# Order of two ScalarE jobs in the last stage of a metaformer layer: transposed copies and normalising

## The chip, the cores and the metric

The kernel runs on one core of one Trainium2 chip. The metric is the device time of one execution in microseconds; the time of a kernel is the median of its runs. One further execution was recorded by the profiler, and all rows below are from that one.

## What is computed

The input `x` is a grid of 384 × 384 tokens with 128 channels each. A gated convolution block comes first, then a mixture-of-experts block:

```
xn = layer_norm(layer_norm(x))
left, right = (xn @ Wl + bl) * sigmoid(xn @ Wlg + blg), the same with Wr
out_gate = sigmoid(xn @ Wog + bog)
out = einsum('bkjd,bkid->bijd', left, right) / n
x = x + (layer_norm(out) * out_gate) @ Wo + bo
t = layer_norm(x)                       # per token
logits = t @ gate_w.T + gate_b          # 64 experts
probs = softmax(logits, over all tokens)
each expert takes its 8 best tokens, pools them, runs a two-layer network
its output is added back to those 8 tokens
```

## The kernel before, in words

The engines run programs of their own and meet at semaphores. The tokens are cut into 144 steps (`STEPS`) of 1024 tokens, a step into two halves `h` of 512, a half into four tiles of 128 tokens. There are three stages and a tail. Stage 1 normalises the input and computes left, right and gate for each step; stage 2 runs over the 128 channels and multiplies left and right; both store their results in DRAM. Stage 3 runs over the 144 steps again: it ends the convolution block, writes the sum to the output, normalises each token and computes the expert logits with their maxima. The tail picks the tokens and runs the experts.

The change is in stage 3 on ScalarE (`stage3`, lines 942 to 953). Buffers there are double: the parity `b` of a step picks one. Each engine has a loop body that is written out by hand, with jobs of several steps in one pass. In the pass of step s the jobs, in order, are:

- SP (lines 553 to 564) asks for the statistics rows of s+3, the mixed and gate rows of s+2 (`load_mixed`, L526 and L527, once the gate product of step s is done), stores the result of s−1 (L545), and asks for the `x` rows of s+1 (L537).
- TensorE (lines 1431 to 1440): the outer products of s+1 (L1401), the projection of s (L1410, L1411), the logits of s−3 (L1428), the transposes of s−2 (L1420).
- VectorE (lines 1175 to 1188): the weighted sum of s+1 (L1127), the statistics of s−1 (L1157), the residual of s for its first half (L1138), maximum and its place in the logits of s−3 (L1167, L1173), and a small residual sum of s for the first tile of the second half (`add_rest`, L1146).
- GpSimd (lines 727 to 739): a column copy for s+1 (L694), the gate product of s+1 for both halves (L699), the variances of s−1 (L717), every other step a copy of the maxima (L709, L710), the reciprocal root of s−1 (`scales`, L725), and the rest of the residual sum of s (`residual_rest`, L705).
- ScalarE: negated maximum of s−4 (L904), scaling of the projection's second half of s (`scale_rest`, four instructions, L921), exponentials of s−4 (L911), normalising of s−1 (`normalise`, eight instructions, L939), copies of the transposed tiles of s−2 (`copy_transposed`, two instructions, L930).

What waits for what, around the two ScalarE jobs: normalising of step n waits for the root of n on GpSimd (`s_n3`) and for the transposes of n−2, which read the same buffer `ys` (`s_t3`). It signals `s_y3` after each half; the transposes of n wait for it, and so do VectorE's residual and ScalarE's scaling of step n+2, which write the buffer `summed` that normalising reads. The copies of step n wait for the transposes of n, a half at a time (`s_t3`), and for the logits of n−2 (`s_l3`); they write `yt` and signal `s_p3`. TensorE's logits of n wait for `s_p3` of n, and its transposes of n for the copies of n−1, which read the same PSUM banks.

Round these two jobs the other signals are: the weighted sum of n waits for the loaded rows of n and signals the gate product; the gate product of n releases the projection of n and the loads of n+2; the maximum of n waits for the logits of n; the scaling of n releases VectorE's and GpSimd's parts of the second half's residual sum.

The program at the end of this section prints the function that the change touches and its caller.

Of the kernel before, what the change touches and what calls it, by code (L numbers as in the profile page):

```python
# [46 lines left out]
def shifted(i, b, k):  # L47

    return i + (b + k) // 2, (b + k) % 2


def in_range(i, b, k, steps):

    return not isinstance(i, int) or 0 <= 2 * i + b + k < steps


def mark(per_step, step, k):


    return per_step * (step + 2) + k  # L60
# [54 lines left out]
def build(nc, x, norm_a, norm_b, Wl, bl, Wr, br, Wlg, blg, Wrg, brg, Wog, bog, on_a, on_b, Wo, bo,  # L115
          gate_w, gate_b, weight1, weight2, out):
    STEPS, DIM = x.shape[0], x.shape[3]
# [24 lines left out]
    with ExitStack() as ctx:  # L142
# [659 lines left out]
        def _(act):  # L802
# [97 lines left out]
            def negate_max(i, b):  # L900
                s = 2 * i + b
                act.wait_ge(s_m3, mark(2, s, 1))
                act.wait_ge(s_e3, mark(1, s - 1, 1))
                nc.scalar.activation(negmax[:, b], mx[:, b, 0:1], ACT.Copy, scale=-1.0).then_inc(s_k3, 1)  # L904

            def exponentials(i, b):
                s = 2 * i + b
                act.wait_ge(s_m3, mark(2, s, 2))
                act.wait_ge(s_k3, mark(1, s, 1))
                act.wait_ge(s_e3, mark(1, s - 1, 1))  # L910
                nc.scalar.activation(expo[:, :], ps[6 + b][:, :], ACT.Exp, bias=negmax[:, b],  # L911
                                     accum_out=csum[:, bass.ds(s, 1)]).then_inc(s_e3, 1)

            def scale_rest(i, b):
                s = 2 * i + b
                act.wait_ge(s_rc, mark(1, s, 1))
                act.wait_ge(s_ost[b], 16 * i)
                act.wait_ge(s_y3, mark(2, s - 2, 2))
                act.wait_ge(s_z3, mark(2, s, 2))
                for c in range(TILES):  # L920
                    last = nc.scalar.activation(summed[:, b, 1, c], ps[3][:, c * P:(c + 1) * P], ACT.Copy,  # L921
                                                scale=rcol[:, b, TILES + c:TILES + c + 1])
                last.then_inc(s_zr, 1)

            def copy_transposed(i, b):
                s = 2 * i + b
                act.wait_ge(s_l3, mark(2, s - 2, 2))
                for h in range(2):
                    act.wait_ge(s_t3, mark(2, s, h + 1))
                    nc.scalar.copy(yt[:, b, h], ps[4 + h][:, :]).then_inc(s_p3, 1)  # L930

            def normalise(i, b):
                s = 2 * i + b
                act.wait_ge(s_n3, mark(1, s, 1))
                act.wait_ge(s_t3, mark(2, s - 2, 2))
                for h in range(2):
                    for c in range(TILES):
                        k = TILES * h + c
                        last = nc.scalar.activation(ys[:, b, h, c], summed[:, b, h, c], ACT.Copy, scale=rs[:, b, k:k + 1])  # L939
                    last.then_inc(s_y3, 1)  # L940

            def stage3(i):
                for b in range(2):
                    if in_range(i, b, -4, STEPS):
                        negate_max(*shifted(i, b, -4))
                    if in_range(i, b, 0, STEPS):
                        scale_rest(i, b)
                    if in_range(i, b, -4, STEPS):
                        exponentials(*shifted(i, b, -4))
                    if in_range(i, b, -1, STEPS):  # L950
                        normalise(*shifted(i, b, -1))
                    if in_range(i, b, -2, STEPS):
                        copy_transposed(*shifted(i, b, -2))

            pairs(act, STEPS, stage3, drain=2, lead=3)


# [563 lines left out]
```

## Time and profile before

| | us |
|---|---|
| median of 3 runs | 2871.52 |
| lowest and highest of them | 2870.32, 2882.18 |
| profiled execution, its time | 2869.07 |
| profiled execution, span from first to last instruction | 2867.3 |

The time is what counts; the span is the part of it that the trace covers. Busy shares on the profile's page are shares of the span. In the span, stage 3 lies from about 1870 to 2760 us; the tail follows. In a timeline a row can stand for several like instructions in a row (x2, x8); its second number is the time from the first's start to the last's end, and a number in square brackets is how long the engine was idle just before, with what ended it.

### The profile page before, as it was taken

The numbers are of one execution on the slowest core, as the hardware profiler recorded it, in microseconds if no ns is written. First come the engines' busy times: TensorE is split into PE (matmuls) and PEld (weight loads), VectorE is DVE, ScalarE is ACT, GpSimd is POOL, SyncE is SP. The second block draws the span as 40 slices with busy tenths as digits, with TensorE's granted clock in tenths as the row PEclk, the third lists the DMA queues.
The fourth block names the chain that finished last, engine by engine and source line by source line (L and its number), as shares of the span: only waits on it lengthen the run. The fifth ranks groups of instructions, "written<-read, shape, count | busy, mean of one in ns | idle before, by whom it ended". The sixth has DMA issues, their size and how long they took to land. (4 is left out here: it accounts for less than half of the span.)

```text
span 2867.3 us, 65804 instructions
## 1 busy us (share of the span) xinstructions
PE 2604.6 (91%) x15074; PEld 2142.3 (75%) x15074; DVE 2393.0 (83%) x4702; ACT 2264.0 (79%) x4430; POOL 1818.6 (63%) x1935
## 2 busy tenths in 40 slices
PE   7999999999999999899999999589989999999945
PEld 6888888888888887888888889566666666666623
DVE  6777777777777776899999999978898888888972
ACT  6888888888888887788888877668888888888840
POOL 7888888888888888000000000179999999999941
PEclk9999999999999999999999999889999999999977
DMA  5777777777777776999999999689999999999997
GB/s 190 272 272 270 268 264 272 272 270 268 264 272 272 270 267 246 322 332 338 329 329 339 331 324 330 243 321 351 352 345 352 347 350 352 352 350 346 353 342 237
DMA packets 280205, 872.96 MB, mean 304 GB/s; under 512 B 28286, under 2 KB 80656, under 8 KB 280176
## 3 DMA queue, kind: packets, MB, share of 16 engines
q1 hardware_dynamic: 276640, 871.37, 83.7%
q10 hardware_dynamic: 2896, 0.70, 0.1%
q0 software_dynamic: 640, 0.54, 0.1%
q8 instruction: 14, 0.23, 0.0%
q14 instruction: 15, 0.12, 0.0%
HBM read 492.97 MB, written 379.52 MB: 304 GB/s over the span
## 5 line engine op out<-in xcount | busy, mean ns | idle before, releaser
L1342 PE MATMUL banks<-x_parts,w_parts 128*128 128x512 f32 x4320 | 1068.5, 399 | 3.4 <-POOL x_parts L637 3.4
L1342 PEld LDWEIGHTS banks<-x_parts,w_parts 128*128 128x128 f32 x4320 | 791.9, 189 | 165.6 <-POOL x_parts L637 3.8
L1377 PE MATMUL banks<-left_parts,right_parts 128*128 128x384 f32 x3456 | 630.0, 340 | 60.2 <-ACT arena L874 52.0
L1377 PEld LDWEIGHTS banks<-left_parts,right_parts 128*128 128x128 f32 x3456 | 602.9, 190 | 87.1 <-issue 82.2
L1020 DVE SCALAR_TENSOR_TENSOR arena<-banks,cols,arena 128x512 f32<-128x512 f32 x576 | 406.5, 747 | 248.1 <-ACT arena L839 243.2
L939 ACT ACTIVATE work<-arena,rs 128x128 f32<-128x128 f32 x1152 | 352.6, 389 | 134.3 <-POOL rs L725 134.3
L686 POOL DMA_DIRECT2D coef<-yt x3 | 1.5, 515 | 688.5 <-DVE yt L1071 688.5
L1410 PE MATMUL banks<-wo_sb,arena 128*128 128x128 f32 x2304 | 394.8, 300 | 2.1 <-DVE arena L1138 2.1
L699 POOL TENSOR_TENSOR arena<-arena,work 128x512 f32<-128x512 f32 x288 | 360.2, 1271 | 54.2 <-DVE arena L1127 54.1
L1410 PEld LDWEIGHTS banks<-wo_sb,arena 128*128 128x128 f32 x2304 | 362.2, 193 | 35.6 <-POOL arena L699 2.9
L637 POOL TENSOR_TENSOR x_parts<-xn,x_parts 128x512 fp32r<-128x512 f32 x288 | 372.0, 1292 | 6.6 <-ACT x_parts L827 6.6
L631 POOL TENSOR_SCALAR arena<-arena,bn,rs 128x128 f32<-128x128 f32 x432 | 366.1, 856 | 0.5 <-POOL rs L624 0.5
L624 POOL TENSOR_TENSOR rs<-vv,mhalf 128x8 f32<-128x8 f32 x144 | 239.1, 1660 | 165.1 <-DVE vv L1003 165.1
L845 ACT ACTIVATE arena<-banks,cols 128x512 f32<-128x512 f32 x288 | 198.5, 689 | 180.9 <-PE banks L1342 180.9
L1428 PE MATMUL banks<-yt,gate_t 128*64 128x512 f32 x576 | 214.5, 615 | 83.9 <-ACT yt L930 80.7
L1010 DVE TENSOR_SCALAR arena<-arena,bn,rs 128x128 f32<-128x128 f32 x720 | 260.0, 439 | 5.7 <-POOL rs L624 5.4
L1411 PE MATMUL banks<-coef,statrow 128*128 128x128 bf16 x1152 | 253.4, 220 | 0.0
L725 POOL TENSOR_TENSOR rs<-vv,mhalf 128x8 f32<-128x8 f32 x144 | 237.3, 1648 | 20.1 <-POOL vv L717 19.5
L856 ACT CAST right_parts<-arena 128x1152 fp32r<-128x1152 f32 x128 | 148.6, 1161 | 114.2 <-DMA arena<-right_d 95.7
L827 ACT ACTIVATE xn<-banks,cols 128x512 f32<-128x512 f32 x288 | 224.3, 779 | 2.0 <-PE banks L1331 2.0
L827 ACT ACTIVATE x_parts<-banks,cols 128x512 fp32r<-128x512 f32 x288 | 222.6, 773 | 0.0
L1000 DVE BATCH_NORM_STATS2 bn<-arena 128x6 f32<-128x256 f32 x576 | 207.4, 421 | 6.3 <-DMA arena<-in_x_dram 6.3
(209 smaller groups left out, 4196.8 us busy)
## 6 DMA issues: line engine op xcount, KB each, us to landing
arena<-in_x_dram SPq DMA_DIRECT2D x144, 512.0 KB, 3.4
left_d<-arena SPq DMA_DIRECT2D x144, 512.0 KB, 2.6
right_d<-arena SPq DMA_DIRECT2D x144, 512.0 KB, 3.4
gate_d<-arena SPq DMA_DIRECT2D x144, 512.0 KB, 4.2
arena<-right_d SPq DMA_DIRECT2D x128, 576.0 KB, 5.7
arena<-left_d SPq DMA_DIRECT2D x128, 576.0 KB, 6.7
mixed_d<-arena SPq DMA_DIRECT2D x128, 576.0 KB, 4.3
work<-mixed_d SPq DMA_DIRECT2D x144, 512.0 KB, 4.7
```

The costliest lines, as they stand in the source:

```text
L624: nc.gpsimd.tensor_tensor(rs[:, b], vv[:, b], mhalf[:, 0:2 * TILES], ALU.pow).then_inc(s_rstd, 1)
L631: last = nc.gpsimd.tensor_scalar(xhat[:, b, t], xin[:, b, t], mean_of(b, t), rs[:, b, t:t + 1], ALU.subtract, ALU.mult)
L637: nc.gpsimd.tensor_tensor(x_parts[:, LO, b, c], xn[:, b, c], x_parts[:, HI, b, c], ALU.subtract).then_inc(s_lo, 1)
L699: nc.gpsimd.tensor_tensor(gated[:, b, h], gated[:, b, h], gt[:, b, h], ALU.mult).then_inc(s_g3, 1)
L827: last = nc.scalar.activation(dst, ps[c][:, :], ACT.Identity, bias=cols[:, B_COL:B_COL + 1], scale=cols[:, A_COL:A_COL + 1])
L939: last = nc.scalar.activation(ys[:, b, h, c], summed[:, b, h, c], ACT.Copy, scale=rs[:, b, k:k + 1])
L1010: last = nc.vector.tensor_scalar(xhat[:, b, t], xin[:, b, t], mean_of(b, t), rs[:, b, t:t + 1], ALU.subtract, ALU.mult)
L1020: nc.vector.scalar_tensor_tensor(out=dst[:, b, CHUNK * c:CHUNK * (c + 1)], in0=ps[bank][:, :], scalar=cols[:, col:col + 1], in1=sig[:, c], ...
L1342: last = nc.tensor.matmul(ps[2 + k][:, :], w_parts[:, wq, k], x_parts[:, xq, b, c], start=((wq, xq) == TERMS[0]), stop=((wq, xq) == TERMS[ ...
L1377: last = nc.tensor.matmul(ps[NT * b + t][:, 0:GRID], lr_parts[RIGHT][:, rq, b, k, t * P:(t + 1) * P], lr_parts[LEFT][:, lq, b, k], start=( ...
L1410: nc.tensor.matmul(ps[2 + h][:, tok], gated[:, b, h, tok], wo_sb[:, :], start=True, stop=False)
L1411: last = nc.tensor.matmul(ps[2 + h][:, tok], statrow[:, r, h, tok], coef[:, 1, :], start=False, stop=True)
```

## The change

In ScalarE's pass of stage 3 the call of `copy_transposed` for step s−2 moves ahead of the call of `normalise` for step s−1. Nothing else differs.

```diff
@@ -947,10 +947,10 @@
                         scale_rest(i, b)
                     if in_range(i, b, -4, STEPS):
                         exponentials(*shifted(i, b, -4))
+                    if in_range(i, b, -2, STEPS):
+                        copy_transposed(*shifted(i, b, -2))
                     if in_range(i, b, -1, STEPS):
                         normalise(*shifted(i, b, -1))
-                    if in_range(i, b, -2, STEPS):
-                        copy_transposed(*shifted(i, b, -2))
```

## Rows read from the trace of the kernel before

**Rows 1.** The page: busy time, share of the span and instructions of each engine.

```profile
PE 2604.6 (91%) x15074; PEld 2142.3 (75%) x15074; DVE 2393.0 (83%) x4702; ACT 2264.0 (79%) x4430; POOL 1818.6 (63%) x1935
```

**Rows 2.** Windows: length, busy by engine, TensorE clock, DMA share, GB/s.

```profile
2200.00:2300.00 100.00, 91.12 (x630) 67.00 (x630) 89.43 (x229) 84.92 (x279) 91.87 (x115) 1.00 0.97 349
2300.00:2400.00 100.00, 90.81 (x626) 66.39 (x624) 89.61 (x230) 85.37 (x280) 91.10 (x114) 1.00 0.96 350
1895.00:1900.00 5.00, 5.00 (x36) 3.46 (x34) 4.61 (x12) 4.46 (x16) 4.30 (x6) 1.00 1.03 415
1900.00:1905.00 5.00, 4.12 (x35) 3.66 (x34) 4.85 (x11) 3.70 (x13) 4.04 (x5) 1.00 1.02 399
```

**Rows 3.** Line 939: ns least/median/most, first and last start in us.

```profile
L939 ACT ACTIVATE work<-arena,rs x1152: 384/387/414, 1884.4 to 2755.8; 128x128 f32<-128x128 f32 x192
```

**Rows 4.** Waits from 2000 to 2700 us: total us, times, longest.

```profile
ACT work L939 <- POOL rs L725: 104.8, 115, 1.7
...
PE banks L1428 <- ACT yt L930: 61.9, 62, 1.3
DVE mx L1167 <- PE banks L1428: 52.5, 56, 1.0
POOL arena L699 <- DVE arena L1127: 41.1, 59, 1.0
...
DVE arena L1127 <- DMA work<-gate_d: 1.0, 3, 0.5
```

**Rows 5.** Timeline of ScalarE, three passes: start us, us, instruction, [idle before].

```profile
2305.25 2.45 ACT L939 ACTIVATE work<-arena,rs 128x128 f32<-128x128 f32 x8 [1.36 <-POOL rs L725]
2307.60 1.05 ACT L930 COPY yt<-banks 128x512 f32<-128x512 f32 x2
...
2311.24 2.45 ACT L939 ACTIVATE work<-arena,rs 128x128 f32<-128x128 f32 x8 [0.79 <-POOL rs L725]
...
2317.78 2.45 ACT L939 ACTIVATE work<-arena,rs 128x128 f32<-128x128 f32 x8 [1.36 <-POOL rs L725]
```

**Rows 6.** Timeline of TensorE: transposes, logits, next transposes.

```profile
2303.16 1.09 PE L1420 MATMUL banks<-ident,work 128*128 128x128 f32 x8
...
2308.32 1.46 PE L1428 MATMUL banks<-yt,gate_t 128*64 128x512 f32 x4 [1.03 <-ACT yt L930]
2309.71 1.09 PE L1420 MATMUL banks<-ident,work 128*128 128x128 f32 x8
```

**Rows 7.** Timeline of VectorE: maximum, small sum, weighted sum, residual.

```profile
2310.02 0.70 DVE L1167 MAX8 mx<-banks 128x8 f32<-128x512 f32 x1 [0.48 <-PE banks L1428]
...
2311.56 0.77 DVE L1146 TENSOR_TENSOR arena<-arena,work 128x128 f32<-128x128 f32 x1
2312.24 1.39 DVE L1127 SCALAR_TENSOR_TENSOR arena<-work,cols,banks 128x512 f32<-128x512 f32 x2
...
2317.55 0.27 DVE L1146 TENSOR_TENSOR arena<-arena,work 128x128 f32<-128x128 f32 x1
2317.73 1.40 DVE L1127 SCALAR_TENSOR_TENSOR arena<-work,cols,banks 128x512 f32<-128x512 f32 x2
...
2320.47 1.13 DVE L1138 SCALAR_TENSOR_TENSOR arena<-banks,rcol,work 128x128 f32<-128x128 f32 x4
```

**Rows 8.** Timeline of GpSimd: residual part and gate product, two passes.

```profile
2311.17 1.00 POOL L705 TENSOR_TENSOR arena<-arena,work 128x384 f32<-128x384 f32 x1
...
2313.06 2.50 POOL L699 TENSOR_TENSOR arena<-arena,work 128x512 f32<-128x512 f32 x2 [0.69 <-DVE arena L1127]
...
2317.62 1.06 POOL L705 TENSOR_TENSOR arena<-arena,work 128x384 f32<-128x384 f32 x1
...
2318.78 2.50 POOL L699 TENSOR_TENSOR arena<-arena,work 128x512 f32<-128x512 f32 x2
```

**Rows 9.** Line 527, the gate load, from 2000 to 2700 us: issue to landing.

```profile
DMA to landing us min/median/max: 5.2/7.3/8.3
```

**Rows 10.** Line 1146 from 2000 to 2700 us: ns least/median/most, first and last start.

```profile
L1146 DVE TENSOR_TENSOR arena<-arena,work x115: 270/333/925, 1999.9 to 2695.0; 128x128 f32<-128x128 f32 x115
```

## The prediction
> **What bounds the kernel now.** I began with the busy line of the page: no engine is busy all the time, and TensorE leads with 91% [rows 1]. Such shares are averages over three stages, and the change touches only the last, so the second view is the table of stretches, taken inside that stage. TensorE, VectorE and GpSimd are each busy some 90 of 100 us there, ScalarE 85, and the DMA engines have a share of 0.96 to 0.97 at 349 to 350 GB/s [rows 2]. Nothing is full, so something goes round in a circle of waits.
>
> How long is one step? ScalarE's normalising starts first at 1884.4 (step 0) and last at 2755.8 (the last of eight instructions of step 143, some 2.1 us behind its first); 869.3 us over 143 steps is 6.08 us a step [rows 3]. The stretch of 700 us behind the next numbers so holds 115 steps.
>
> The list of waits in that stretch names the circle [rows 4]. ScalarE waits 104.8 us, in every step, for GpSimd's reciprocal root (L725) ahead of normalising (L939). TensorE waits 61.9 us, in 62 of 115 steps, for ScalarE's copies (L930) ahead of the logits (L1428). VectorE waits 52.5 us in 56 steps for the logits ahead of its maximum (L1167). GpSimd waits 41.1 us in 59 steps for VectorE's weighted sum (L1127) ahead of its gate product (L699). It is one wait handed on, in every other step.
>
> The timelines show the handing on. ScalarE has finished the exponentials at 2303.89, stands idle 1.36 us until the root is there, normalises from 2305.25 for 2.45 us and only then copies, from 2307.60 [rows 5]. But the transposed tiles that it copies were written at 2303.16 to 2304.25; and the logits, next on TensorE, had to wait 1.03 us, to 2308.32, for those copies [rows 6]. VectorE's maximum therefore starts 0.48 us late at 2310.02, its small residual sum (L1146) comes at 2311.56, the weighted sum at 2312.24 [rows 7], and GpSimd's gate product at 2313.06 after 0.69 us of idling [rows 8]. The next gate product follows at 2318.78, 5.72 us on and without a wait [rows 8]. So steps of 5.72 us take turns with steps that are some 0.7 longer.
>
> **The change part by part.** It adds no instruction, no wait and no DMA; two copies and their waits move ahead of eight normalising instructions on ScalarE. Nothing on SP or GpSimd is moved, but every queue is passed through.
>
> *The copies, moved earlier.* They are ready to run from 2303.9 (end of the exponentials) and need both halves of the transposes, done by 2304.25. The two copies take 1.05 us [rows 5], so they end at about 2304.95 to 2305.0, inside the idle stretch that ends at 2305.25. Their cost there is nothing, covered by the wait for the root. ScalarE's idle time is 104.8/115 = 0.91 us a step on average, so in steps with a shorter wait up to some 0.2 to 0.5 us of the copies sticks out; I take 0, because the transposes themselves come earlier once the logits ahead of them no longer wait.
>
> *Normalising, moved later.* It starts at 2305.25 as before, as the root decides. Behind it stand, on ScalarE, the next step's four scalings of the projection; they come some 1 us earlier, since the copies no longer precede them. Who waits for normalising: the transposes of the same step, which stand behind the logits, and VectorE's residual two steps on. There the margin is small: one normalising ends at 2317.78 + 2.45 = 2320.23 [rows 5] and the residual starts at 2320.47 [rows 7], 0.24 us later.
>
> *The logits.* The copies now are done an iteration before TensorE asks, so the 1.03 us go, then VectorE's 0.48 (its mean is 52.5/56 = 0.94), then GpSimd's wait. What is late next? The pace of each engine without its wait: TensorE 6.55 − 1.03 = 5.52 from transposes to transposes (2303.16 to 2309.71) [rows 6], VectorE 5.49 from weighted sum to weighted sum (2312.24 to 2317.73) [rows 7], ScalarE 6.08 − 0.91 = 5.17, GpSimd 5.72. GpSimd is the slowest engine: all of its waiting is 41.1/115 = 0.357 us a step, 51 us over 143 steps. That is the upper end of the gain.
>
> *The DMA queues.* They are the cost that the change does not name. A step moves 350 GB/s × 6.08 us = 2.13 MB, with the engines at a share of 0.96 to 0.97. If a share of 1.00 is the most, a step can't go below 6.08 × 0.965 = 5.87 us. Against this stands ten us at the stage's start with 415 and 399 GB/s at 1.03 and 1.02 [rows 2]; at 400 GB/s a step's bytes take 5.3 us, less than GpSimd's 5.72. Ten us are less than two steps and can hold more of the quicker transfers than a whole step does, so I take the value of the long stretches, 5.87, and keep 5.72 as the other end. The landing times point the same way: a gate load lands 5.2 to 8.3 us after its issue, 7.3 in the median [rows 9]; there are two buffers, VectorE waited for one only 3 times in 115 steps [rows 4], and two steps become up to 0.7 us shorter.
>
> *VectorE's small residual sum and GpSimd.* At 2317.55 it takes 0.27 us, and GpSimd's part of the same sum (L705) starts 0.07 us behind it. At 2311.56, where L705 has been running since 2311.17, it takes 0.77 and ends with it [rows 7, 8]; over the stretch it lies between 0.270 and 0.925 [rows 10]. The row that the forecast rests on is 0.27: VectorE's pace of 5.49 leaves it 0.2 us a step ahead of GpSimd. The Trainium skill, SBUF — State Buffer, section "SBUF: two separate sides", says that VectorE with two SBUF inputs and GpSimd take a shared port pair as an exclusive lock and that the loser blocks for the other's whole instruction. The trace agrees (0.77 beside 0.27 us), and by that rule a GpSimd that never idles blocks this sum in every step in which it comes late; that result is the second rival.
>
> *Sum.* The circle loses 0.357 us a step; the loads take back 5.87 − 5.72 = 0.15. Left are 6.08 − 5.87 = 0.21 us × 143 = 30 us. Start, drain and the tail behind the stage I cost at nothing: their instructions are the same, and the tail moves forward as a whole. The profiled execution took 2869.1 us, 2.4 under the median of the runs shown (2871.5), so 2839 by it and 2841 by the median.
>
> **The rivals.**
>
> *First: GpSimd sets the pace.* If the DMA engines can go past a share of 1.00, as in the ten us named, all 0.357 us stay: 51 us, 2820. For it: those ten us, and that waits for loads hardly exist now. Against it: landing times that rise with load.
>
> *Second: the gain is taken back.* The loads come late, or the small residual sum falls behind GpSimd's part. One blocked sum costs 0.925 − 0.270 = 0.66 us, about the 0.69 that GpSimd waits now; if it happens in every other step, the step is 5.72 + 0.33 = 6.05 and the time 2867. For it: the sum starts only 0.07 us ahead of GpSimd's part in the good steps now. Against it: nothing but a late load or late normalising would push it back.
>
> *Third: slower.* ScalarE now stands at the copies until TensorE has transposed, with normalising queued behind. If TensorE's transposes end later than about 0.5 us ahead of the root, normalising starts late; beyond the 0.24 us of margin the residual starts late, the small sum falls into GpSimd's part, and the weighted sum, the gate product and with it TensorE's next projection are late: a new circle. At one blocked sum of 0.66 in three of four steps the step is 5.72 + 0.50 = 6.22, 20 us more; in every step, with the 0.24 us overshoot, 6.62, 77 us more: 2891 to 2949. For it: in one of the steps shown the transposes end at 2310.80, and the copies would end at about 2311.4, while normalising could start at 2311.24 [rows 5, 6]. Against it: that pass of the transposes was itself late by the 1.03 us that go away.
>
> That the change does not do what it says I rule out: ScalarE runs its instructions in written order.
>
> **How the numbers follow.** Loads set the pace (5.80 to 5.95 us a step, 2831 to 2853): 0.42, the likeliest, 2841. GpSimd sets it (2818 to 2831): 0.22. Gain taken back, within 14 us either way: 0.20. Slower: 0.16. A half per cent, 14 us, is about what a measurement of this kernel can tell from no change. Faster so has 0.64, same 0.20, slower 0.16. The range from 2818 to 2880 takes in the first two cases and most of the third, and leaves out the slower one.
>
> **What would show it.** In the new trace the copies must sit between the exponentials and normalising, and TensorE's wait for L930 ahead of the logits must be gone, VectorE's ahead of the maximum with it. Right in the forecast's step on the loads: VectorE's weighted sum now waits for gate loads, a DMA share near 1.00, steps near 5.87. For the first rival: steps of 5.72 and no wait at L699. For the second: steps near 6.05, L1146 often over 0.7 us. For the third: ScalarE waiting at L930 for L1420, and the residual waiting for normalising. The forecast is wrong if TensorE's wait goes and GpSimd's wait at L699 stays as it was.

## The result, and the profile after

| | before | after |
|---|---|---|
| median, us (11 runs each) | 2871.89 | 2862.33 |
| ratio, 95% interval | | 0.9969, 0.9954 to 0.9983 |
| profiled execution, us | 2869.07 | 2853.43 |
| its span, us | 2867.3 | 2851.6 |
| stage 3, first to last start of L939, us | 871.4 | 866.7 |
| one step of stage 3, us | 6.08 | 6.05 |

The change saves some 9 us (5 to 13 by the interval). The forecast was a saving of 30. The two profiled executions differ by more, 15.7 us of span, but 9.1 of that lies ahead of stage 3, where the two kernels are the same; in the executions profiled for this study stage 3 starts anywhere between 1875 and 1891 us. So the stage is judged by its own length. It gives 4.7 us, the tail 1.9.

The page after, busy time by engine; it answers to [rows 1]. Only VectorE and ScalarE are busier than before, though no instruction was added. On VectorE it is the small sum (below); on ScalarE it is mostly the copies, 619 ns each in the mean from 2000 to 2700 us beside 571 before, for a reason that was not traced:

```profile
PE 2565.5 (90%) x15074; PEld 2098.2 (74%) x15074; DVE 2425.1 (85%) x4702; ACT 2281.5 (80%) x4430; POOL 1814.8 (64%) x1935
```

Line 939 after (ns least/median/most, first and last start), which answers to [rows 3]; the step is (2742.0 − 1875.3 − 2.1)/143 = 6.046 us:

```profile
L939 ACT ACTIVATE work<-arena,rs x1152: 384/387/453, 1875.3 to 2742.0; 128x128 f32<-128x128 f32 x192
```

The list of waits after, 2000 to 2700 us (total us, times, longest), which answers to [rows 4]:

```profile
PE banks L1410 <- DVE arena L1138: 87.8, 116, 1.5
ACT work L939 <- POOL rs L725: 84.5, 116, 1.2
...
POOL arena L699 <- DVE arena L1127: 41.0, 60, 0.7
...
DVE mx L1167 <- POOL late L710: 21.8, 58, 0.4
...
POOL rs L725 <- POOL vv L717: 15.9, 58, 0.3
DVE arena L1127 <- DMA work<-gate_d: 0.7, 2, 0.4
```

Three things are to be seen. (The first row, TensorE's wait for the residual ahead of the projection, is new too; the forecast did not name it, and no run here tests it.) TensorE's wait for the copies (L930) and VectorE's for the logits (L1428), 61.9 and 52.5 us before, are not in the list any more. GpSimd's wait ahead of the gate product (L699) is there as it was: 41.0 us in 60 steps beside 41.1 in 59. And a row has come up that was next to nothing: VectorE's maximum (L1167) waits in every other step for L710, the second of GpSimd's two copies of the maxima. Before, the same row read:

```profile
DVE mx L1167 <- POOL late L710: 0.3, 1, 0.3
```

The timeline of ScalarE after (start, duration, idle time before), which answers to [rows 5]. The copies now stand in the idle time ahead of the root, and normalising starts when the root allows it:

```profile
2302.56 1.10 ACT L930 COPY yt<-banks 128x512 f32<-128x512 f32 x2
2304.84 2.45 ACT L939 ACTIVATE work<-arena,rs 128x128 f32<-128x128 f32 x8 [1.18 <-POOL rs L725]
...
2310.42 2.45 ACT L939 ACTIVATE work<-arena,rs 128x128 f32<-128x128 f32 x8 [0.24 <-POOL rs L725]
```

The timeline of VectorE after, two passes, which answers to [rows 7]:

```profile
2304.52 0.27 DVE L1146 TENSOR_TENSOR arena<-arena,work 128x128 f32<-128x128 f32 x1
2304.71 1.40 DVE L1127 SCALAR_TENSOR_TENSOR arena<-work,cols,banks 128x512 f32<-128x512 f32 x2
...
2309.05 0.70 DVE L1167 MAX8 mx<-banks 128x8 f32<-128x512 f32 x1 [0.39 <-POOL late L710]
...
2310.58 0.92 DVE L1146 TENSOR_TENSOR arena<-arena,work 128x128 f32<-128x128 f32 x1
2311.43 1.39 DVE L1127 SCALAR_TENSOR_TENSOR arena<-work,cols,banks 128x512 f32<-128x512 f32 x2
```

The timeline of GpSimd after, the same passes, which answers to [rows 8]:

```profile
2304.69 1.00 POOL L705 TENSOR_TENSOR arena<-arena,work 128x384 f32<-128x384 f32 x1
...
2305.78 2.52 POOL L699 TENSOR_TENSOR arena<-arena,work 128x512 f32<-128x512 f32 x2
...
2308.53 0.21 POOL L710 CAST late<-ix 128x16 uint32 x1
2308.74 1.65 POOL L725 TENSOR_TENSOR rs<-vv,mhalf 128x8 f32<-128x8 f32 x1
2310.36 1.00 POOL L705 TENSOR_TENSOR arena<-arena,work 128x384 f32<-128x384 f32 x1
...
2312.24 2.50 POOL L699 TENSOR_TENSOR arena<-arena,work 128x512 f32<-128x512 f32 x2 [0.69 <-DVE arena L1127]
```

Read them side by side. The maxima and their places have one buffer for a pair of steps (`mx`, `ix`). `best_values` waits for three signals: the logits (`s_l3`), the copy of the pair before (`s_q3`, sent by `keep`, L709 and L710) and the exponentials' use of the maxima (`s_k3`). Every other step it needs the copy made by GpSimd in the same pass, and that stands there behind the gate product (2.52 us) and the variances. With the logits out of the way the copy comes last: the maximum starts at 2309.05, 0.39 late. The small residual sum so starts at 2310.58, 0.22 us behind GpSimd's part of the sum (L705, 2310.36), and takes 0.92 us in place of 0.27. Without the 0.39 it would have started at 2310.19, 0.17 ahead of L705. The blocked sum makes the weighted sum late (2311.43), and the gate product waits 0.69 us, as before. A wait of 0.39 us costs 0.39 + 0.65 us on VectorE.

Why exactly as before? In both kernels the blocked sum ends a fixed time behind L705, wherever in L705 it started: 2312.33 against 2312.17 in [rows 7, 8], 2311.50 against 2311.36 after. In the median over the stretch it is 0.15 us in both, though the sum starts 0.24 us before the end of L705 in one and 0.78 in the other. What the maximum gained by being less late, the sum lost by waiting longer for L705, and the weighted sum starts at the same place in GpSimd's pass.

Line 1146 after, 2000 to 2700 us, which answers to [rows 10]: the median has gone from 333 to 918 ns.

```profile
L1146 DVE TENSOR_TENSOR arena<-arena,work x115: 272/918/1020, 2001.8 to 2694.0; 128x128 f32<-128x128 f32 x115
```

### The profile page after: what moved, and what is told of

It is laid out like the page before. It is cut to its first block and busy times, and to the rows that moved or that the text cites. A ratio compares the mean times of both kernels' runs of the same rounds, so it can differ in the third digit from the quotient of the medians.

```text
span 2851.6 us, 65804 instructions
## 1 busy us (share of the span) xinstructions
PE 2565.5 (90%) x15074; PEld 2098.2 (74%) x15074; DVE 2425.1 (85%) x4702; ACT 2281.5 (80%) x4430; POOL 1814.8 (64%) x1935
## 5 line engine op out<-in xcount | busy, mean ns | idle before, releaser
L1410 PE MATMUL banks<-wo_sb,arena 128*128 128x128 f32 x2304 | 405.3, 305 | 107.7 <-DVE arena L1138 107.5
L1410 PEld LDWEIGHTS banks<-wo_sb,arena 128*128 128x128 f32 x2304 | 350.9, 192 | 182.6 <-POOL arena L699 168.6
L939 ACT ACTIVATE work<-arena,rs 128x128 f32<-128x128 f32 x1152 | 352.6, 389 | 106.7 <-POOL rs L725 106.7
L699 POOL TENSOR_TENSOR arena<-arena,work 128x512 f32<-128x512 f32 x288 | 360.8, 1275 | 53.6 <-DVE arena L1127 53.5
L725 POOL TENSOR_TENSOR rs<-vv,mhalf 128x8 f32<-128x8 f32 x144 | 237.1, 1647 | 20.2 <-POOL vv L717 19.9
L1420 PEld LDWEIGHTS banks<-ident,work 128*128 128x128 f32 x1152 | 123.3, 140 | 117.9 <-issue 73.0
```

What stands on the lines that cost most here:

```text
L699: nc.gpsimd.tensor_tensor(gated[:, b, h], gated[:, b, h], gt[:, b, h], ALU.mult).then_inc(s_g3, 1)
L1410: nc.tensor.matmul(ps[2 + h][:, tok], gated[:, b, h, tok], wo_sb[:, :], start=True, stop=False)
```

## The experiments

The theory after reading the two traces: `keep` makes the maximum late, the late maximum pushes the small sum into L705, and the blocked sum gives the gain back. Rivals: the gain went to the loads; or the blocking was what held the kernel before too, and the copies never mattered. Times are medians, with the ratio to the kernel before run on the same chip. A step is the distance of the first and last start of `normalise`, less 2.1 us, over 143, in the one profiled execution. The last two columns split it: GpSimd's wait for the weighted sum (L699) per step over 2000 to 2700 us, and what is left, GpSimd's own pace. Lines of the views are those of each run's own kernel.

| kernel | us | ratio, 95% interval | step | GpSimd's wait | the rest |
|---|---|---|---|---|---|
| before | 2871.89 | | 6.08 | 0.36 | 5.72 |
| after | 2862.33 | 0.9969 (0.9954 to 0.9983) | 6.05 | 0.35 | 5.69 |
| A, `keep` first | 2840.42 | 0.9893 (0.9856 to 0.9929) | 5.87 | 0.08 | 5.79 |
| B, small sum first | 2854.57 | 0.9935 (0.9916 to 0.9955) | 5.86 | 0.15 | 5.71 |
| C, before + B's move | 2872.55 | 1.0000 (0.9984 to 1.0017) | 6.07 | 0.40 | 5.68 |
| D, half the x loads | 2863.90 | 0.9974 (0.9959 to 0.9989) | 6.04 | 0.35 | 5.69 |
| E, A and B | 2834.92 | 0.9882 (0.9851 to 0.9913) | 5.83 | 0.04 | 5.79 |
| F, before + A's move | 2880.88 | 1.0038 (1.0023 to 1.0053) | 6.19 | 0.35 | 5.85 |
| G, E and D | 2836.01 | 0.9874 (0.9845 to 0.9904) | 5.83 | 0.04 | 5.79 |
| H, `keep` late | 2947.17 | 1.0258 (1.0235 to 1.0282) | 6.65 | 0.87 | 5.78 |
| I, B and D | 2824.08 | 0.9846 (0.9812 to 0.9880) | 5.80 | 0.09 | 5.70 |
| J, small sum from PSUM | 2840.92 | 0.9897 (0.9866 to 0.9928) | 5.94 | 0.28 | 5.66 |
| K, B and J | 2834.32 | 0.9890 (0.9854 to 0.9926) | 5.86 | 0.18 | 5.68 |

Medians of 4 to 6 runs (A, B, E, G to K) and a single profiled step don't rank kernels whose intervals overlap. The profiled executions of after, B, C, D, E and K are the fastest of their runs and those of H, I and J the slowest, so a step can flatter its kernel or the other way. B is the clearest case: its profiled execution took 2844.2 us, its other runs 2853.6 to 2856.9.

**A. `keep` at the head of GpSimd's pass.** From the kernel after:

```diff
                 for b in range(2):
+                    if b and in_range(i, b, -4, STEPS):
+                        keep(i - 2)
                     if in_range(i, b, 1, STEPS):
                         columns(*shifted(i, b, 1))
...
-                    if b and in_range(i, b, -4, STEPS):
-                        keep(i - 2)
                     if in_range(i, b, -1, STEPS):
                         scales(*shifted(i, b, -1))
```

> The changed kernel, but GpSimd copies the maxima (L709, L710 of the changed kernel) at the head of its pass, ahead of the column copy and the gate product. Theory 'keep and port': in the changed kernel VectorE's maximum waits 0.38 us in every other step for that copy, so the small residual sum falls just behind GpSimd's part of the sum (L705), is blocked there (0.92 instead of 0.27 us), and GpSimd's gate product then waits 0.69 us for the weighted sum. Without the wait the sum is 0.27 us in every step, GpSimd's wait at the gate product falls from 41 us to under 8 in 700, the step from 6.05 to 5.72 to 5.80 us, the time to 2815 to 2830. Rival 'loads' (the forecast): the wait goes but gate loads take its place, the step stays at 5.87 or above, 2836 or more. Rival 'elsewhere': neither wait nor step change, 2862.

Measured: 2840.42 us, a step of 5.87. The waits of this kernel, 2000 to 2700 us:

```profile
POOL rs L725 <- POOL vv L717: 32.3, 118, 0.3
DVE arena L1127 <- DMA work<-gate_d: 28.4, 44, 1.2
...
DVE arena L1138 <- ACT work L939: 11.5, 40, 0.4
POOL arena L699 <- DVE arena L1127: 10.0, 24, 0.8
```

The row with L710 is gone, GpSimd's wait at L699 has fallen from 41.0 to 10.0 us, and the small sum's median is 272 ns: the wait for `keep` was what held the sum and, through it, GpSimd. The theory's step, time and wait (under 8 us) are missed all the same; 5.87 and 2840 are what the rival 'loads' gave, and the weighted sum does wait for gate loads now. But by then GpSimd waits for the weighted sum only 0.08 us a step. The first row is the price of the move: the root waits 0.3 us behind the variances in every step, where `keep` used to lie in that gap every other step (15.9 us after).

**B. The small sum right behind the residual, ahead of the maximum.** From the kernel after:

```diff
                         residual(i, b)
+                    if in_range(i, b, 0, STEPS):
+                        add_rest(i, b)
                     if in_range(i, b, -3, STEPS):
                         best_values(*shifted(i, b, -3))
                         best_places(*shifted(i, b, -3))
-                    if in_range(i, b, 0, STEPS):
-                        add_rest(i, b)
```

> The changed kernel, but VectorE's small residual sum stands right behind the residual, ahead of the maximum. Theory 'keep and port': the maximum still waits about 0.38 us for GpSimd's copy in every other step, but nothing that shares with L705 stands behind it, so the small sum takes 0.27 us in nearly every step, GpSimd's wait at the gate product goes to under 8 us in 700, the step to 5.72 to 5.80 us, the time to 2815 to 2830. Rival 'loads': 5.87 or above, VectorE's weighted sum waits for gate loads, 2836 or more. Rival 'the wait itself': if the 0.38 us and not the blocking is what costs, the step falls by at most 0.65/2 less than that, to 6.00 or so, 2855.

Measured: 2854.57 us, a step of 5.86; the theory's step and time are missed. Line 1146 in this kernel, 2000 to 2700 us:

```profile
L1146 DVE TENSOR_TENSOR arena<-arena,work x119: 268/282/300, 2000.1 to 2694.5; 128x128 f32<-128x128 f32 x119
```

The maximum in the same stretch (busy, mean ns | idle before):

```profile
L1167 DVE MAX8 mx<-banks 128x8 f32<-128x512 f32 x119 | 83.0, 698 | 8.0 <-issue 3.9
```

Not one of 119 sums is blocked. But the sum now stands ahead of the maximum and fills most of its wait as well: 8.0 us of idling are left of 21.8, none of them put down to L710. So B takes away the blocking and most of the wait, and does not tell by itself which of the two costs; J does. In the one execution profiled the step is as short as in A. By the median B gains only 8 us on the kernel after, where A gains 22; 2855 is what the rival 'the wait itself' gave, and what the slower runs lose is not shown.

**C. The same move in the kernel before.** The diff is B's.

> The kernel before, with the same move of the small residual sum and the old order on ScalarE. Theory 'keep and port': there the late logits delay the maximum by up to 0.95 us in every other step and the small sum behind it is blocked too; with the sum moved ahead, the wait for the logits stays but the blocking goes, and GpSimd's wait at the gate product falls to under 20 us in 700; the step is 5.75 to 5.95 us, 2825 to 2852. Rival 'logits' (as the prediction told the circle): the wait of TensorE for ScalarE's copies is what costs, and the step stays within 0.05 of 6.08, 2866 to 2879.

Measured: no change, 1.0000. The theory expected a gain here and is wrong; the rival, the prediction's own circle, had it. The waits of this kernel, 2000 to 2700 us:

```profile
PE banks L1428 <- ACT yt L930: 64.0, 61, 1.2
...
POOL arena L699 <- DVE arena L1127: 45.5, 61, 0.9
DVE arena L1146 <- ACT arena L921: 40.5, 58, 0.7
```

After the move the sum is never blocked (at most 294 ns), but in every other step it waits some 0.7 us for ScalarE's scaling, which still stands behind the late copies; TensorE's wait for them is untouched, and GpSimd's at L699 stays. So removing the blocking alone brings nothing while the copies are late, and the rival by which they never mattered falls. What the blocking cost before is not priced by this run, as another wait takes its place. The change was needed; it was not enough.

**D. Half of the x loads of stage 3.** From the kernel after; from step 4 on stage 3 loads only half of each step's `x` rows and adds old rows for the other half, so the output is not the layer's (in G and I too). Lines behind the edit are one higher.

```diff
+                n = 2 * TILES if isinstance(i, int) and i < 2 else TILES
-                sp.dma_start(wv[:, 2, b].rearrange(...), x[2 * i + b]).then_inc(s_x3[b], 16)
+                sp.dma_start(wv[:, 2, b].rearrange(...)[:, 0:n], x[2 * i + b][:, 0:n]).then_inc(s_x3[b], 16)
```

> The changed kernel, but from step 4 on the loads of x in stage 3 fetch only the first half of their tokens (256 instead of 512 KB; the second half of the sum then uses old rows), an eighth of a step's bytes less. Theory 'keep and port': loads don't set the pace, the DMA share falls to about 0.85, the step stays at 6.05 within 0.03, 2855 to 2868. Rival 'loads': the step falls towards 5.72, below 2845.

Measured: 2863.90 us, as after. The windows of this kernel (length, busy by engine, clock, DMA share, GB/s):

```profile
2300.00:2400.00 100.00, 87.92 (x632) 62.94 (x631) 93.28 (x231) 87.85 (x281) 92.21 (x118) 1.00 0.87 306
```

Its waits, 2000 to 2700 us:

```profile
POOL arena L700 <- DVE arena L1128: 41.0, 60, 0.8
...
DVE mx L1168 <- POOL late L711: 21.2, 57, 0.4
```

The DMA share is 0.87 in place of 0.96, and both waits stand to within 0.6 us. The loads do not set the pace of the changed kernel.

**E and G. Both moves, and both moves with half the x loads.** The diffs are those of A and B, and D on top.

> The changed kernel with both moves: GpSimd's copy of the maxima at the head of its pass and VectorE's small residual sum right behind the residual. Theory 'keep and port, then loads': either move alone already opens the circle and leaves the gate loads as the bound (5.87 and 5.86 us a step, DMA share 0.98), so both together bring no more: 5.84 to 5.88 us a step, 2836 to 2850, and VectorE's weighted sum waits 20 to 40 us in 700 for gate loads. Rival 'GpSimd next': if what is left in the two single moves is still GpSimd's circle, both together go to 5.72 to 5.78, below 2830.

> Both moves, and from step 4 on the loads of x in stage 3 fetch only the first half of their tokens (an eighth of a step's bytes less; the second half of the sum uses old rows). Theory 'keep and port, then loads': the waits for gate loads go, the step falls to GpSimd's own pace of 5.72 to 5.76 us, the time to 2818 to 2830, with a DMA share near 0.92. Rival 'loads are not the bound of the two moves': no change against both moves alone, within 0.02 us a step.

Measured: 2834.92 and 2836.01 us, a step of 5.83 in both. E came out just below the theory's step and time; G was to fall to 2818 to 2830 and did not. So the bytes do not bound E, and the theory that the loads come next fell here. The waits of E, 2000 to 2700 us:

```profile
POOL rs L725 <- POOL vv L717: 32.5, 119, 0.3
...
DVE arena L1127 <- DMA work<-gate_d: 13.2, 26, 1.2
POOL arena L699 <- DVE arena L1127: 4.8, 12, 1.0
```

The 13.2 us of waiting for gate loads do not go with an eighth of the bytes either (14.5 us in G). GpSimd waits for VectorE 0.04 us a step. What bounds E is GpSimd's own pace, 5.79, of which (32.5 − 15.9)/119 = 0.14 us is the gap that `keep` no longer fills.

**F. A's move in the kernel before.**

> The kernel before with GpSimd's copy of the maxima at the head of its pass and the old order on ScalarE. Theory 'keep and port': before the change the maximum waits for the logits, and only 0.3 us in 700 for that copy, so the move brings nothing: the step stays at 6.08 within 0.04 us, 2866 to 2879. Rival 'keep alone': the copy's place costs in either order; the step falls below 6.0, 2860 or less.

Measured: slower, 1.0038, by 0.11 us a step, which neither side had expected. The waits of this kernel, 2000 to 2700 us:

```profile
DVE mx L1167 <- PE banks L1428: 54.2, 57, 1.0
...
POOL arena L699 <- DVE arena L1127: 39.0, 56, 1.1
POOL rs L725 <- POOL vv L717: 30.9, 113, 0.3
```

The same row before:

```profile
POOL rs L725 <- POOL vv L717: 16.0, 58, 0.3
```

VectorE's wait for the logits is that of before (54.2 beside 52.5 us), and the root's gap is idle in every step here too: (30.9 − 16.0)/113 = 0.13 us a step is added to a circle that nothing has opened.

**H. `keep` later still, behind the root.** From the kernel after: the call of `keep` moves behind that of `scales`.

```diff
-                    if b and in_range(i, b, -4, STEPS):
-                        keep(i - 2)
                     if in_range(i, b, -1, STEPS):
                         scales(*shifted(i, b, -1))
+                    if b and in_range(i, b, -4, STEPS):
+                        keep(i - 2)
```

> The changed kernel with GpSimd's copy of the maxima later still, behind the reciprocal root. Theory 'keep and port': the maximum then waits about 2 us instead of 0.38 in every other step, and the weighted sum and the gate product come some 1 us later there although the small sum now falls behind L705 and is no longer blocked: two steps of 12.1 become 13.0 to 13.4, a step 6.5 to 6.7, the time 2925 to 2955. Rival 'elsewhere': the copy's place doesn't matter, 2862.

Measured: 2947.17 us and 6.65 us a step, as the theory had it. The waits of this kernel, 2000 to 2700 us:

```profile
DVE mx L1167 <- POOL late L710: 122.9, 53, 2.3
...
POOL arena L699 <- DVE arena L1127: 91.8, 52, 1.8
```

The wait for `keep` grows from 21.8 to 122.9 us and takes GpSimd's own wait with it. The small sum is not blocked here (at most 275 ns): a wait of up to 2.3 us is late enough to cost by itself. Earlier, as it was and later give steps of 5.87, 6.05 and 6.65: the place of two copies of 0.2 us sets the time.

**I. B with half the x loads.**

> The changed kernel with VectorE's small residual sum right behind the residual, and from step 4 on only the first half of the tokens in the loads of x (an eighth of a step's bytes less; the second half of the sum uses old rows). With GpSimd's copy left where it was, GpSimd's own pace is 5.72 us a step, and the small sum moved alone left 5.86 with VectorE waiting 22.7 us in 700 for gate loads. Theory 'bytes': those waits shrink and the step falls to 5.72 to 5.78, 2820 to 2838. Rival 'not the bytes' (as with both moves, where an eighth less left the step at 5.83): the waits for gate loads stay and the step is within 0.03 of 5.86.

Measured: 2824.08 us, in the theory's range, with a step of 5.80 between the two sides' values. The waits of this kernel, 2000 to 2700 us (lines one higher):

```profile
DVE arena L1128 <- DMA work<-gate_d: 12.4, 24, 1.1
POOL arena L700 <- DVE arena L1128: 11.1, 22, 1.2
```

Against B (22.7 and 17.4 us) about half of the wait for gate loads goes with an eighth of the bytes (256 KB of 2.13 MB a step). So bytes are part of what bounds B, which is not so in E; GpSimd's own 5.70 us are close behind.

**J and K. The small sum reads the projection from PSUM**, without and with B's move. ScalarE scales three tiles in place of four, and the sum does the scaling of the fourth; two waits on the sum are added, one on GpSimd and one on TensorE. Most lines are one higher than after; the sum's is the same.

```diff
 def add_rest(i, b):
...
-    nc.vector.tensor_tensor(some, some, wv[:, 2, b, 1, 0:WHOLE * P], ALU.add).then_inc(s_da, 1)
+    nc.vector.scalar_tensor_tensor(out=summed[:, b, 1, 0], in0=ps[3][:, 0:P], scalar=rcol[:, b, TILES:TILES + 1],
+                                   in1=xs[:, b, 1, 0], op0=ALU.mult, op1=ALU.add).then_inc(s_da, 1)
 def scale_rest(i, b):
-    for c in range(TILES):
+    for c in range(WHOLE, TILES):
 # columns (GpSimd)
+    pool.wait_ge(s_da, mark(1, s - 2, 1))
 # project (TensorE)
+    if h:
+        pe.wait_ge(s_da, mark(1, s - 1, 1))
```

> The changed kernel with the order of every engine's jobs as it is, but the small residual sum reads the projection's tile from PSUM and scales it itself, so that one of its two inputs no longer lies in SBUF; ScalarE scales three tiles instead of four. Theory 'keep and port': what the 0.38 us of waiting for GpSimd's copy costs is the blocking behind it; this sum is not blocked beside GpSimd's part (some 0.34 us in every step, though it still starts behind it), and the step falls from 6.05 to 5.77 to 5.88 us, the time to 2820 to 2840. Rival 'late is late': GpSimd's part holds this sum too (over 0.7 us in every other step), or the 0.38 us alone keeps the circle: 6.0 us or more, 2855 or more.

> The same sum from PSUM, and it stands right behind the residual. Theory 'keep and port': the port was no longer in the way with the early sum, so this brings no more than ScalarE's shorter pass can: 5.80 to 5.88 us a step as with the early sum alone, 2835 to 2855. Rival: GpSimd was still held by the early sum's two SBUF inputs; then 5.72 to 5.78, below 2835.

Measured: J 2840.92 us, just above the expected 2820 to 2840, with a step of 5.94, longer than expected; K 2834.32 us with a step of 5.86, the step as the theory had it, the time just below its range, where the rival had it. VectorE's groups in J by form, 2000 to 2700 us (busy, mean ns | idle before):

```profile
L1168 DVE MAX8 mx<-banks 128x8 f32<-128x512 f32 x117 | 81.2, 694 | 20.6 <-POOL late L711 19.7 <-PE banks L1431 0.9
...
L1146 DVE SCALAR_TENSOR_TENSOR arena<-banks,rcol,work 128x128 f32<-128x128 f32 x117 | 38.8, 332 | 0.0
```

The timeline of VectorE in J:

```profile
2303.26 0.33 DVE L1146 SCALAR_TENSOR_TENSOR arena<-banks,rcol,work 128x128 f32<-128x128 f32 x1
```

The timeline of GpSimd in J, the same pass:

```profile
2303.03 1.00 POOL L706 TENSOR_TENSOR arena<-arena,work 128x384 f32<-128x384 f32 x1
```

J separates late from blocked. The maximum waits for `keep` as after (19.7 us), and the sum still starts behind GpSimd's part, 0.23 us here, but takes 0.33 us beside it. Against after, 21 us are gained (2862.3 − 2840.9). What is left is 0.28 us a step of GpSimd's wait, from gate loads and from the maximum that is still late. ScalarE's pass is a scaling shorter as well, but ScalarE only waits longer for the root with it (101.8 us beside 84.5).

The rival of K has a point: GpSimd's root takes 1698 ns in the median in B and 1648 in K. So B's early sum held GpSimd by 0.05 us a step, some 7 us in 143 steps. The medians of B and K are 20 us apart with overlapping intervals; the rest is not explained.

## Why the prediction was wrong

- **The copies at no cost, and the waits that go.** Right. The copies lie in the wait for the root, which still lasts 1.18 and 0.24 us behind them in the two passes shown. TensorE's and VectorE's waits of [rows 4] are gone.
- **The third rival's margin.** ScalarE never waits at the copies for the transposes in the list after, and the residual does not wait for normalising. In A, at shorter steps, it does: 11.5 us in 40 steps. The margin of 0.24 us was real, but not what decided.
- **The failed step: VectorE's small residual sum and GpSimd.** "The row that the forecast rests on is 0.27: VectorE's pace of 5.49 leaves it 0.2 us a step ahead of GpSimd." The pace was reckoned with the wait for the logits taken out and nothing in its place. But the maximum has a second wait, for `keep`, which the late logits had covered (0.3 us in the list before) and which the signals named ahead of the prediction leave out. It costs 0.39 us every other step, more than the 0.2 of lead, and the sum then loses 0.65 behind L705. A shows that the wait is the cause, H that the time follows it, J that the blocked sum is the way by which most of it costs.
- **The second rival** had the place (the sum behind L705 every other step), the price (0.66, measured 0.65) and the step (6.05, measured 6.046), but not the cause. It saw nothing but late loads or late normalising that could do it; the loads waited for come to 0.7 us in 116 steps. Its chance of 0.20 was low for that reason. The test named in the text, that TensorE's wait goes and GpSimd's at L699 stays, is what happened.
- **The loads.** The forecast's term of 0.15 us a step is not there in the changed kernel: an eighth of the bytes less brings nothing (D). With the circle open it is not a floor at 5.87 either: E makes a step in 5.83 with all its loads, and G is no faster. GpSimd's wait of 0.15 us in B, part of it for loads (0.09 in I), has the term's size, but it is 0.08 in A and 0.04 in E. The forecast of 5.87 a step and 2841 us is what A runs at (5.87 and 2840), and that is luck: of the 0.15 that A has above 5.72 only 0.08 is a wait of GpSimd's, and the rest lies in its own pass, where the idle gap at the root has grown by 0.14.
- **The first rival**, steps of 5.72 at GpSimd's pace, was not reached by any run; the nearest is I with 5.80 and less to load.
- **What stays open.** Stage 3 gives 4.7 us by the profiled steps, and the median 9.6. The rest is less than what the start of stage 3 varies by from one execution to the next. And of those 4.7 us none comes from the wait at L699; it is in the rest of GpSimd's pass (5.72 to 5.69). There L705 has become shorter, by 26 ns in the mean, 3.7 us over 143 steps; first the row before, then after (busy, mean ns | idle before):

```profile
L705 POOL TENSOR_TENSOR arena<-arena,work 128x384 f32<-128x384 f32 x115 | 118.2, 1027 | 0.0
L705 POOL TENSOR_TENSOR arena<-arena,work 128x384 f32<-128x384 f32 x116 | 116.1, 1001 | 0.0
```

  In the good step shown before, the sum started 0.07 us ahead of L705, which then took 1.06 us (2317.62 in [rows 8]); after, it starts 0.17 ahead (2304.52 against 2304.69) and L705 takes 1.00. No run tests this by itself.

E and K run 1.2 and 1.1% below the kernel before, three and a half to four times what the change alone brings.

## What to carry to other kernels

An instruction that waits for several signals shows only the last one in a list of waits. Before a wait is costed away, look up every signal of that instruction in the code and find when each was last sent: the second latest is the new limit. And where an engine's work is a fraction of a microsecond ahead of something that can block it, reckon with the blocked duration as soon as any new wait is longer than the lead.

## What the runs showed of the hardware

- The small sum, with two SBUF inputs, takes 0.92 us after when it starts 0.22 us behind L705, and 0.27 us when it starts ahead; with one input in PSUM it takes 0.33 us beside the same L705 (J). The Trainium skill, SBUF — State Buffer, section "SBUF: two separate sides", puts a VectorE instruction with two SBUF inputs under an exclusive lock with a GpSimd instruction that reads SBUF, held by whichever starts first for its whole instruction. J agrees with the condition, and L705's rows with the lock: the blocked sum ends 0.15 us behind L705.
- GpSimd's root (L725), which reads SBUF too, behaves otherwise. The timeline of C, VectorE and GpSimd in one pass:

```profile
2305.89 0.29 DVE L1146 TENSOR_TENSOR arena<-arena,work 128x128 f32<-128x128 f32 x1 [0.58 <-ACT arena L921]
```

```profile
2305.32 1.65 POOL L725 TENSOR_TENSOR rs<-vv,mhalf 128x8 f32<-128x8 f32 x1
```

  The sum starts 0.57 us into the root, 1.08 before its end, and takes 0.29 us. By the lock that the Trainium skill states in the section just named it would have waited out the 1.08. The measurement decides: for this instruction the lock does not show as held to the end. The root pays a little when a sum starts just ahead of it, as in B (sum at 2304.47, root at 2304.52 for 1.73 us), whose root has a median of 1698 ns beside 1647 after (least/median/most):

```profile
L725 POOL TENSOR_TENSOR rs<-vv,mhalf x119: 1646/1698/1805, 2000.0 to 2694.6; 128x8 f32<-128x8 f32 x119
```

- In B the DMA engines ran at a share of 1.00 with 370 GB/s for 100 us, above the 350 that the forecast had seen over long stretches. The window:

```profile
1900.00:2000.00 100.00, 91.25 (x650) 64.47 (x648) 93.53 (x243) 90.53 (x291) 96.05 (x120) 1.00 1.00 370
```
